# Transposes and scores of an attention step alternate on TensorE, and the probabilities are applied ahead of such a step

## The diff under test

A token I takes the place of S in every step. It first makes the waits of the scores of step k and of the transposes of step k - 2, and then issues a transpose, a score, a transpose, a score, four of each. T is left only behind the last pair. The four W of a graph now come ahead of the scores of steps 2 and 6; before, they came behind the scores and transposes.

```diff
--- before.py
+++ after.py
@@ -146,14 +146,14 @@
 
 
 
-    PE_ORDER = """S0 T6' H1' O0'
-                  S1 T7' Q0
-                  S2 T0 W4' W5' W6' W7' Q1
-                  S3 T1 Q2
-                  S4 T2 Q3
-                  S5 T3 O1'
-                  S6 T4 W0 W1 W2 W3 V0
-                  S7 T5 H0 V1"""
+    PE_ORDER = """I0 H1' O0'
+                  I1 Q0
+                  W4' W5' W6' W7' I2 Q1
+                  I3 Q2
+                  I4 Q3
+                  I5 O1'
+                  W0 W1 W2 W3 I6 V0
+                  I7 H0 V1"""
 
     ACT_ORDER = """H1' C6' E0
                    C7' E1
@@ -192,8 +192,8 @@
                                     xZ0 C5 E7 F7""",
              ("dve", PAIRS - 1): """R7' L0 B0 xN0 R0 L1 X0' B1 F0 L2 R1 O1' B2 F1 R2 L3 B3 F2 R3 L4 B4 F3
                                     R4 L5 B5 F4 L6 R5 X1' xY0 B6 F5 O0 R6 L7 xZ0 B7 F6""",
-             ("pe", PAIRS - 1): """S0 T6' O0' S1 T7' S2 T0 W4' W5' W6' W7' S3 T1 S4 T2 S5 T3 O1' S6 T4 xZ0
-                                   W0 W1 W2 W3 S7 T5""",
+             ("pe", PAIRS - 1): """I0 O0' I1 W4' W5' W6' W7' I2 I3 I4 I5 O1' I6 xZ0
+                                   W0 W1 W2 W3 I7""",
              ("act", PAIRS): "C6' C7' O1' xA2 xZ1 xA3 xZ2 xA0+ xZ3 xA1+",
              ("dve", PAIRS): "R7' xN1 X0' xY1 F7 O1' xM0 xZ1 xN0+ X1' xY2 xZ2 xY3 xZ3 xN1+",
              ("pe", PAIRS): "O0' T6' xZ1 T7' W4' W5' W6' W7' xM0 O1' xZ2"}
@@ -459,14 +459,23 @@
                     front(k)
                     continue
                 g, c, slot = k // C, k % C, k % 4
-                if token == "S":
+                if token == "I":
                     if c == 0:
                         wait(pe, stacked[g], STACKS * (j + 1))
                     wait(pe, logits_ready, STEPS * j + k - 1)
+                    turned = STEPS * j + k - 2
+                    wait(pe, normed, turned + 1)
+                    wait(pe, probT_ready, turned - 1)
                     for r in range(R):
-                        last = nc.tensor.matmul(scores_ps[:, k % 2, r], stack[:, g, r, 0, c], stack[:, g, r, 1, c],
-                                                start=True, stop=True)
-                    last.then_inc(scored, 1)
+                        if not isinstance(turned, int) or turned >= 0:
+                            turn = nc.tensor.transpose(probT_ps[:, k % 2, r], prob[:, (k - 2) % 4, r], ident[:])
+                        else:
+                            turn = None
+                        score = nc.tensor.matmul(scores_ps[:, k % 2, r], stack[:, g, r, 0, c], stack[:, g, r, 1, c],
+                                                 start=True, stop=True)
+                    score.then_inc(scored, 1)
+                    if turn is not None:
+                        turn.then_inc(transposed, 1)
                 elif token == "T":
                     wait(pe, normed, STEPS * j + k + 1)
                     wait(pe, probT_ready, STEPS * j + k - 1)
```

## What the kernel has to compute

```python
h = jnp.maximum(_layernorm(x, axis=-1), 0.0)
q, k, v = split_heads(h @ Wq.T), split_heads(h @ Wk.T), split_heads(h @ Wv.T)   # 16 heads of 32
a = jnp.einsum('bhnd,bhmd->bhnm', q, k) * scale + (adj + adj)[:, None]
p = jax.nn.softmax(a, axis=-1)            # rows that are all zero give 0
o = jnp.einsum('bhnm,bhmd->bhnd', p, v)
x = x + o.transpose(0, 2, 1, 3).reshape(B, N, D) @ Wo.T
...
# then a layer that picks one of four experts per graph, with a batch norm; the change doesn't touch it
```

## Baseline

| | |
|---|---|
| time, median of 3 | 1441.63 us (1438.88 to 1443.36) |
| span of the profiled execution | 1437.6 us |
| mean granted TensorE clock | 0.991 |
| PE busy | 1392.1 us, 97% |
| PEld busy | 1242.5 us, 86% |
| DVE, ACT, POOL busy | 78%, 70%, 31% |
| chain that ended last | PE 76%, SPq 9%, DMA 4%, ACT 3%, DVE 2% |

### One profiled run, no edit

How to read it: one execution, slowest core, us unless ns; L and a number is a source line. 1 busy time by engine, 2 the same in 40 slices (tenths; PEclk the granted TensorE clock), 3 DMA queues, 4 the chain that set the end, 5 groups by cost and what they waited for, 6 DMA issues and landing times.

```text
span 1437.6 us, 38008 instructions
## 1 busy us (share of the span) xinstructions
PE 1392.1 (97%) x11138; PEld 1242.5 (86%) x11139; DVE 1125.4 (78%) x2697; ACT 1010.9 (70%) x3153; POOL 444.7 (31%) x532
## 2 busy tenths in 40 slices
PE   7899999999999999999999999999988999999896
PEld 6898899999989998898999998999977888888785
DVE  4777788887778887787777877887788777777696
ACT  4677777777777777777777777777786665665496
POOL 0232232332323323223323232233333544444200
PEclk9999999999999999999999999999989999999999
DMA  6966655556666666655566666666543432222799
GB/s 191 262 153 144 159 142 135 135 138 154 153 151 159 153 151 148 142 135 135 135 152 153 153 156 152 155 150 142 151 122 127 161 130 92 89 75 79 271 405 358
DMA packets 141992, 228.26 MB, mean 159 GB/s; under 512 B 18548, under 2 KB 34932, under 8 KB 141940
## 3 DMA queue, kind: packets, MB, share of 16 engines
q1 hardware_dynamic: 133540, 211.12, 56.8%
q10 hardware_dynamic: 8400, 16.52, 3.1%
HBM read 88.10 MB, written 38.80 MB: 88 GB/s over the span
## 4 chain that ended last, share of the span: by engine, by line
PE 76%; SPq 9%; DMA 4%; issue 3%; ACT 3%; DVE 2%; ACTq 1%; POOL 1%; DVEq 0%; POOLq 0%
PE bank L51 39%; PE out_ps L51 12%; SPq L286 8%; PE probT_ps L474 6%; PE scores_ps L467 5%; DMA stack<-qk 3%; PE o_ps L483 3%; PE z_even_ps L1017 2%; PE z_odd_ps L1017 2%; PE bank L524 1%; PE out_ps L1089 1%; ACT prob L342 1%; PE z_even_ps L1081 1%; ACT sums L856 1%; PE router_ps L1027 1%
## 5 line engine op out<-in xcount | busy, mean ns | idle before, releaser
L51 PE MATMUL bank<-w_hi 128*128 128x256 f32 (+1 forms) x2560 | 563.0, 312 | 8.1 <-ACT v L366 5.9
L302 POOL TENSOR_TENSOR prob<-prob,norm 128x512 f32<-128x512 f32 x256 | 266.6, 1041 | 738.9 <-DVE norm L417 738.9
L342 ACT ACTIVATE prob<-logits,neg_max 128x128 f32<-128x128 f32 x1024 | 398.0, 393 | 81.4 <-DVE neg_max L406 81.4
L51 PEld LDWEIGHTS bank<-w_hi 128*128 128x128 f32 x2560 | 416.4, 192 | 41.6 <-issue 13.8
L51 PE MATMUL bank<-w_hi,w_lo 128*128 128x256 f32 x1024 | 291.3, 284 | 0.0
L401 DVE SCALAR_TENSOR_TENSOR logits<-scores_ps,adj 128x512 f32<-128x512 f32 x256 | 176.7, 690 | 101.2 <-PE scores_ps L467 97.6
L349 ACT ACTIVATE probT<-probT_ps 128x512 f32<-128x512 f32 x256 | 153.0, 597 | 100.9 <-PE probT_ps L474 96.5
L51 PEld LDWEIGHTS bank<-w_hi,w_lo 128*128 128x128 f32 x1024 | 196.9, 192 | 0.0
L342 ACT ACTIVATION_READ_ACCUMULATOR prob<-logits,neg_max 128x1 f32 x1024 | 194.2, 190 | 0.0
L406 DVE TENSOR_REDUCE neg_max<-logits 128x4 f32<-128x512 f32 x256 | 175.7, 686 | 8.7
L409 DVE TENSOR_REDUCE abs_max<-logits 128x4 f32<-128x512 f32 x256 | 173.1, 676 | 0.0
(11 more groups left out here) (147 smaller groups left out, 2295.9 us busy)
## 6 DMA issues: line engine op xcount, KB each, us to landing
stack<-qk SPq DMA_DIRECT2D x762, 128.0 KB, 2.6
x_in<-in_x SPq DMA_DIRECT2D x32, 512.0 KB, 4.5
x_res<-in_x SPq DMA_DIRECT2D x64, 256.0 KB, 2.8
x_dram<-x_res SPq DMA_DIRECT2D x64, 256.0 KB, 2.8
x_in<-x_dram SPq DMA_DIRECT2D x32, 512.0 KB, 3.7
y<-outs ACTq DMA_DIRECT2D x15, 1024.0 KB, 14.1
out_dram<-outs SPq DMA_DIRECT2D x20, 256.0 KB, 2.1
outs<-out_dram SPq DMA_DIRECT2D x5, 1024.0 KB, 12.0
```

Source lines behind the costliest of these rows:

```text
L51: last = nc.tensor.matmul(out, a, b, start=(n == 0), stop=(n == len(terms) - 1))
L302: nc.gpsimd.tensor_tensor(prob[:, slot], prob[:, slot], norm[:, slot].unsqueeze(2).to_broadcast([N, R, N]), ALU.mult).then_inc(normed, 1)
L342: last = nc.scalar.activation(prob[:, slot, r], logits[:, slot, r], ACT.Exp, bias=neg_max[:, slot, r:r + 1], accum_out=row_sum[:, slot, r: ...
```

## Forecast, written ahead of the run

The prediction took TensorE to bound the attention stage. From 1441.6 us it took off 41 us for alternating scores and transposes and added 22 us of new waits, giving 1422 us, range 1400 to 1445.

## On the chip

The kernel needs nearly the same time, 0.36% more.

| | before | after |
|---|---|---|
| time, median of 17 | 1441.64 us | 1446.06 us |
| span of the profiled execution | 1437.6 us | 1444.5 us |
| PE busy | 1392.1 us | 1388.6 us |
| PEld busy | 1242.5 us | 1220.0 us |

The ratio of after to before is 1.0036, with a 95% interval of 1.0023 to 1.0049. The kernel became slower by about 5 us.

What follows compares the result with a forecast made beforehand.

Steps and rivals of the forecast that it cites:

- TensorE bounds the attention stage: Attention stage: TensorE is busy 97% of the span, the chain of waits walks between its blocks, its waits there are few.
- A score is limited by loading its weights, and a transpose hides that load: TensorE's scores: 0.10 us each in blocks, about 0.06 us once the weight load is hidden behind a transpose of 0.115 us.
- A pair of transpose and score costs 0.175 us: TensorE's alternating steps: 0.175 instead of 0.215 us, saving 0.16 us a step, 41 us over 256 steps.
- About 0.3 us of room is left at step 3: Between GpSimd's end and step 3's transposes: of 1.84 us of room, about 0.3 us stays after the change.
- New wait of 0.7 us a pair, for v behind the stack transfers: TensorE reaches its wait for v about 1.1 us sooner, transfers don't shrink: 0.7 us in each of 31 pairs, 22 us.
- The sum: Whole kernel: 1441.6 us, less 41 saved by alternation, plus 22 of new wait, gives 1422 us.
- My strongest way to the other side: Transpose and score stay at 0.215 us; later scores and transfers add about 0.5 us a pair: 1457 us; chance of slower 0.16.

## Looking back

### Why the prediction was wrong

The forecast was 1422 us, faster; measured were 1446.06 us, slower by a ratio of 1.0036. The main cause is the move of the application of the probabilities ahead of steps 2 and 6. It delays the scores and transposes of these steps by 1.0 us, and TensorE then waits for what the other engines make: for GpSimd's probabilities at steps 3 and 7 (0.30 and 0.35 us a pair) and for ScalarE's copy of v (0.06 us). These 0.71 us outweigh the 0.55 us a pair that the alternation saves. With the application put back and the alternation kept, the kernel took 1436.86 us beside 1442.19 of before (ratio 0.9962) and an undisturbed pair 32.12 us instead of 32.84. With the move alone it took 1440.75 us beside 1435.01 of before (ratio 1.0041), and a pair 32.97 us instead of 32.68.

- **TensorE bounds the attention stage: right.** An undisturbed pair of 32.68 us became 32.84 us, and 31 times 0.16 us is the slowdown of 5 us.
- **A score is limited by loading its weights, and a transpose hides that load: not settled.** A pair did get cheaper, 0.197 us instead of 0.215, and with half the columns in each score it stayed at 0.20 us, so a score's own stream doesn't set its cost. That the load hides behind the transpose is not shown: a score ends 0.06 us behind its transpose, as estimated, but the profile models these ends.
- **A pair of transpose and score costs 0.175 us: mis-sized, 0.197 us measured.** This is the failed step that decided the sign. The forecast carried over the 0.115 us of a transpose from a run of transposes and added only the 0.06 us of a score's stream. The saving was 0.07 us a step and 17 us in all, not 0.16 and 41. Two readings fit, neither measured by itself. Either the transpose's load outlasts the short stream ahead of it: 0.197 less the 0.113 us that a transpose took in the blocks of four before, (0.62 - 0.28)/3, leaves 0.084 us, an estimate of that load. Or each of the two costs one load, twice the 0.10 us at which the scores of a block came before; then alternation shortens the transpose and not the score. The Trainium skill, "TensorE: Matmul & The Clock Gate", section "LDWEIGHTS (loading the stationary operand)", gives the load as columns over 1.2 in ns, so 107 ns for 128 columns (an estimate by that page). By that figure a pair would cost 0.113 + 0.107 = 0.22 us, no gain at all; the trace's 0.197 us says that on either reading the load here is somewhat shorter.
- **About 0.3 us of room is left at step 3: wrong.** The room before was 1.84 us, between GpSimd's end at 607.37 and the transposes at 609.21. Two terms were named against it without a sum: scores that come 1.01 us later, and one score block, 0.40 us, by which the probabilities are wanted earlier; they leave 0.43 us. Both were too small. The block that follows the projection ahead of step 2 starts in the kernel before, in the kernel after, and in the changed kernel with VectorE's norm of steps 1 and 5 moved ahead of the late logits, at

```profile
603.87 0.56 PE L467 MATMUL scores_ps<-stack 96*128 96x128 f32 x4
...
609.55 1.08 PE L492 MATMUL o_ps<-probT,v 128*32 128x128 f32 x32
...
378.79 1.08 PE L492 MATMUL o_ps<-probT,v 128*32 128x128 f32 x32
```

From there to GpSimd's end took 3.50 us before and 4.93 after, 1.43 us more: the scores start 1.01 us later, and the last of them also ends later, as the four now fill a block of 0.79 us and not of 0.40. And the transposes want the probabilities 0.58 us sooner: they started 5.34 us after that point before, and 4.76 with the norm ahead, where no probabilities were late. 1.84 - 1.43 - 0.58 is below zero: the first transpose waited. With the norm ahead, TensorE's order unchanged, these waits went and the pair fell to 32.53 us.

- **New wait of 0.7 us a pair, for v behind the stack transfers: the size held, the cause did not.** It was 0.71 us, but 0.65 of it for the probabilities, so that the size came out is luck. The wait for v by way of the transfers stayed at 6.1 us over 900 us, against 5.7. It grew to 9.7 us with the application put back, and to 14.5 us with the norm alone moved ahead, there in the slowest of that kernel's executions.
- **The sum.** With the measured terms it is 1441.64 - 17 + 22 = 1447 us, near the 1446.06 measured. The sign hung on the pair's cost. My strongest way to the other side, 1457 us with no gain from alternation, named the late scores but assumed that no load is hidden.

Undoing the waits brings only 5 of 17 us. With the norm and v both moved ahead an undisturbed pair fell to 32.12 us, but the kernel took 1436.94 us, and TensorE waited ten times, up to 1.8 us, for the stack transfers. With the application put back, 29 pairs of the profiled execution took 947.93 us against 955.99 before, 8 of 16 us, and the rest of the span took 5 us more, 2.7 of it in one stretch of the second layer at the lower granted clock, 0.50 against 1.00. Open stays why the clock fell there in the one execution and not in the other, behind idle times of 2.72 and 2.73 us, and what made the part of the lost 8 us in the pairs that the waits for v, 9.7 us against 5.7, don't cover.

### What to carry to other kernels

When short matmuls of two kinds alternate, don't price either by its duration in a run of equals: 0.10 and 0.115 us in blocks became 0.197 us a pair here, not the 0.175 that one hidden load would give. Before moving a block ahead on the engine that bounds the kernel, follow each result that comes later through the fixed orders of the other engines; work that depends on nothing late (here the norm of the step before, and v) can stand ahead of it in their queues. For the room of a hand-over, count the later arrival and the earlier want.

### What was not expected

The move alone makes the steady pairs the same, 32.97 us, and TensorE then has almost no irregular wait, where before it waited seven times for v, up to 1.1 us, in 900 us. ScalarE's q copy, which waited 19.4 us for the stack transfers before, is by then held by its own queue, so the transfers are no longer the last to come. So 29 pairs with the move alone take 956.35 us, no longer than the 955.99 of the kernel before with its irregular waits, and what made the time 0.4% longer there isn't read from these two traces: the trace of the kernel before has a span of 1437.6 us, and beside the move alone that kernel took 1435.01 in the median. A slower order hid a wait, and the faster ones brought it out: 35.4 us for the same copy with the alternation alone.
